# Attention over 64 groups per core: other order of crossings and loads, a longer value ring, other PSUM banks

### What does this kernel compute?

```python
unary = inputs @ unary_w.T + unary_b
unary_weight = softmax(unary, axis=1).reshape(bs * n_head, -1, 1)
query = (inputs @ wq_w.T + wq_b).reshape(bs * n_head, -1, dph)      # key, value alike
mu_query = query - query.mean(axis=1, keepdims=True)                # mu_key alike
pair_weight = softmax(einsum('bnd,bmd->bnm', mu_query, mu_key) / sqrt(dph), axis=2)
attn = unary_weight + pair_weight
output = (attn @ value).reshape(bs, -1, attn_dim)
return output + inputs @ res_w.T + res_b
```

### What does the change do?

The DMA queue's program sends a slot's crossings ahead of its loads, and the crossed values two groups earlier into a ring of six. Odd output products of the double slots go to the first value bank instead of the projection bank. The first value pair of odd groups goes to the score banks. TensorE projects the slot's first query ahead of the first value product; VectorE centres it ahead of the second reciprocal, and takes both token sums earlier in the slot. Two constants are read through the output tile, since the ring needs their room.

```diff
-        ... QK_RING, V_RING, ... = ... 4, 4, ...
+        ... QK_RING, V_RING, ... = ... 4, 6, ...
-        wvru = sb("wvru", [E, VRU])
-        b_row = sb("b_row", [1, VRU])
+        b_row = o_sb[0:1, 0, :, :].rearrange("p b a -> p (b a)")[:, 0:VRU]
+        wvru = o_sb[:, 1, :, :].rearrange("p b a -> p (b a)")[:, 0:VRU]
+        first_value_bank = vru_banks[:, 0:BANK]
         def value_banks(u, pair):
-            return s_banks if u < SPAN and pair == 1 else vru_banks
+            if u < SPAN:
+                return s_banks if pair == 1 else vru_banks
+            return s_banks if u % 2 == 1 and pair == 0 else vru_banks
         def output_bank(d):
...
-            return qk_bank if d % 2 == 1 and d < SINGLE - 7 else o_bank
+            return first_value_bank if d % 2 == 1 and d < SINGLE - 7 else o_bank
         # SyncE
             for s in range(0, SINGLE, 2):
-                if s >= 4:
-                    token_values(s - 5)
-                for t in (s + SPAN + X_RING, s + SPAN + X_RING + 1):
-                    if exists(t):
-                        load_on(t)
+                if s >= 2:
+                    token_values(s - 3)
...
                 cross(s)
                 cross(s + 1)
+                for t in (s + SPAN + X_RING, s + SPAN + X_RING + 1):
+                    if exists(t):
+                        load_on(t)
             for s in range(SINGLE, GROUPS + 7):
-                if s % 2 == 0 and exists(s - 5):
-                    token_values(s - 5)
+                if s % 2 == 0 and exists(s - 3):
+                    token_values(s - 3)
         # VectorE, double slots
+                wait(dve, offset_ready, span(s))
+                centre(s, QUERY)
                 if exists(ca):
                     inverse(ca, 1)
-                wait(dve, offset_ready, span(s))
-                centre(s, QUERY)
+                if s > 0 and exists(s + SPAN + 2):
+                    sums(s + SPAN + 2)
                 values(ua, 0)
...
                 values(ub, 0)
                 if s == 0:
                     sums(SPAN)
-                elif exists(s + SPAN + 2):
-                    sums(s + SPAN + 2)
+                elif exists(s + SPAN + 3):
+                    sums(s + SPAN + 3)
                 centre(s + 1, KEY)
                 values(ub, 1)
-                if s > 0 and exists(s + SPAN + 3):
-                    sums(s + SPAN + 3)
         # TensorE
             def values(u, pair):
                 wait(pe, lo_ready, u + 1)
-                wait(pe, vru_copied, 2 * u + pair - (u < SPAN))
+                if u < SPAN:
+                    wait(pe, vru_copied, 2 * u + pair - 1)
+                elif value_banks(u, pair) is vru_banks:
+                    pe.wait_ge(vru_copied, 2 * u + (pair if u % 2 == 0 else 0))
+                else:
+                    wait(pe, exp_done, 2 * (u - SPAN - 3))
+                    wait_copied(pe, u - SPAN - 6, 1)
             def scores(c):
...
+                elif c % 2 == 1:
+                    pe.wait_ge(vru_copied, min(2 * (c + 2 + SPAN) + 1, 2 * GROUPS))
                 elif c >= 4:
-                    wait_copied(pe, min(c - 4, SINGLE - 7), 1)
-                elif c % 2 == 1:
-                    pe.wait_ge(vru_copied, 2 * SPAN)
+                    wait_copied(pe, c - 4, 1)
             def weighted(d):
...
+                if output_bank(d) is first_value_bank:
+                    pe.wait_ge(vru_copied, 2 * (d + 7 + SPAN))
                 if output_bank(d) is qk_bank:
-                    pe.wait_ge(qk_copied, min(2 * (d + 7), 2 * GROUPS))
+                    pe.wait_ge(qk_copied, 2 * GROUPS)
         # TensorE, double slots
                     weighted(s - 6)
+                project(s, QUERY)
+                wait(pe, o_copied, s - 6)
                 values(ua, 0)
-                wait(pe, o_copied, s - 6)
-                project(s, QUERY)
```

More of the change, by code:

```diff
@@ L64, in sem @@
             return ctx.enter_context(nc.semaphore(name))
-        X_RING, SPLIT_RING, VR_RING, QK_RING, V_RING, ATTN_RING, ROW_RING, OUT_RING = 6, SPAN + 3, SPAN + 10, 4, 4, 4, 4, 3
+        X_RING, SPLIT_RING, VR_RING, QK_RING, V_RING, ATTN_RING, ROW_RING, OUT_RING = 6, SPAN + 3, SPAN + 10, 4, 6, 4, 4, 3
         ident = sb("ident", [128, 128])
@@ L244, in token_values @@
                         sp.dma_start(v[half(h), to:to + n, g, :, :],
-                                     vr[half(g), of:of + n, h, :, :]).then_inc(v_crossed[(t + 1) // 2 % 2], DMA)
+                                     vr[half(g), of:of + n, h, :, :]).then_inc(v_crossed[(t + 1) // 2 % (V_RING // 2)], DMA)
             def store(e):
@@ L727, in weighted @@
             def weighted(d):
-                pe.wait_ge(v_crossed[(d + 1) // 2 % 2], NH * NH * DMA * ((d + 1) // V_RING + 1))
+                pe.wait_ge(v_crossed[(d + 1) // 2 % (V_RING // 2)], NH * NH * DMA * ((d + 1) // V_RING + 1))
                 wait(pe, o_copied, d if SINGLE - 7 <= d < GROUPS - 6 else d - 1)
+                if output_bank(d) is first_value_bank:
+                    pe.wait_ge(vru_copied, 2 * (d + 7 + SPAN))
                 if output_bank(d) is qk_bank:
-                    pe.wait_ge(qk_copied, min(2 * (d + 7), 2 * GROUPS))
+                    pe.wait_ge(qk_copied, 2 * GROUPS)
                 for b in range(GROUP):
```

### What does the profiler show before the change?

The page is one execution under the profiler, slowest core; times in us unless marked ns, Lnnn a source line. Parts: engine busy times, 40 slices in busy tenths (PEclk is TensorE's granted clock), DMA queues, the critical chain, the costliest instruction groups (busy, mean ns, idle before and its releaser), DMA issues.

```text
span 440.6 us, 13541 instructions; the slowest of 8 cores (436.6 to 440.6 us)
## 1 busy us (share of the span) xinstructions
PE 417.2 (95%) x4828; PEld 358.8 (81%) x4828; DVE 359.3 (82%) x818; ACT 298.2 (68%) x1342; POOL 300.4 (68%) x581
## 2 busy tenths in 40 slices
PE   8876899999999999999999999999999999999994
PEld 7754688888888888888988888888888888777874
DVE  4872788888889988888889888998898888776793
ACT  4953356877766667877666677776666776678781
POOL 4920668867776788767776887767778877367760
PEclk9996889999999999999999999999999999999997
DMA  7415356677756776776666578766665455555574
GB/s 190 130 47 136 77 110 148 173 192 170 162 133 171 170 171 180 190 183 135 148 187 170 165 173 193 189 158 138 177 173 155 120 144 132 134 145 148 143 197 140
DMA packets 105012, 68.26 MB, mean 155 GB/s; under 512 B 71921, under 2 KB 88562, under 8 KB 104946
## 3 DMA queue, kind: packets, MB, share of 16 engines
q1 hardware_dynamic: 104946, 67.40, 60.8%
HBM read 17.04 MB, written 16.78 MB: 77 GB/s over the span
## 4 chain that ended last, share of the span: by engine, by line
PE 77%; DVE 13%; ACT 3%; DMA 3%; SPq 2%; issue 1%; POOL 0%; DVEq 0%; POOLq 0%
PE qk_bank L664 9%; PE vru_banks L675 7%; PE o_bank L738 6%; PE t_banks L716 6%; PE qk_bank L666 6%; PE qk_bank L665 6%; PE s_banks L695 5%; PE qk_bank L738 5%; PE vru_banks L676 5%; PE vru_banks L677 5%; PE s_banks L716 5%; PE t_banks L695 5%; DVE qk L463 4%; ACT attn L390 3%; DVE vr L479 3%; DVE neg_max L492 3%
## 5 line engine op out<-in xcount | busy, mean ns | idle before, releaser
L324 POOL TENSOR_SCALAR attn<-attn,row_inv,unary 128x128 f32<-128x128 f32 x504 | 217.8, 449 | 113.8 <-DVE row_inv L498 102.3
L390 ACT ACTIVATE attn<-s_banks,neg_max 128x128 f32<-128x128 f32 x256 | 90.4, 381 | 85.0 <-DVE neg_max L492 84.9
L463 DVE TENSOR_TENSOR qk<-qk_bank,offset 128x512 f32<-128x512 f32 x128 | 88.2, 689 | 36.4 <-PE qk_bank L666 35.1
L479 DVE TENSOR_TENSOR vr<-vru_banks,bvru 128x512 f32<-128x512 f32 x120 | 82.7, 689 | 10.7 <-PE vru_banks L677 8.9
L313 POOL TENSOR_TENSOR x_lo<-x_in,x_hi 128x512 fp32r<-128x512 f32 x64 | 80.7, 1283 | 13.5 <-ACT x_hi L366 13.5
L390 ACT ACTIVATE attn<-t_banks,neg_max 128x128 f32<-128x128 f32 x216 | 77.4, 434 | 6.5 <-DVE neg_max L492 6.5
L675 PE MATMUL vru_banks<-wvru_hi,x_lo 128*128 128x258 f32 x240 | 74.6, 311 | 3.1 <-DVE u_logit L485 2.4
L676 PE MATMUL vru_banks<-wvru_lo,x_hi 128*128 128x258 f32 x240 | 68.7, 286 | 0.0
L677 PE MATMUL vru_banks<-wvru_hi,x_hi 128*128 128x258 f32 x240 | 68.6, 286 | 0.0
L664 PE MATMUL qk_bank<-x_hi,wqk_lo 128*128 128x512 f32 x128 | 61.7, 482 | 5.0 <-DVE qk L463 3.3
L675 PEld LDWEIGHTS vru_banks<-wvru_hi,x_lo 128*128 128x128 f32 x240 | 46.0, 192 | 21.1 <-issue 15.1
(11 more groups left out here) (91 smaller groups left out, 722.7 us busy)
## 6 DMA issues: line engine op xcount, KB each, us to landing
x_in<-x SPq DMA_DIRECT2D x64, 256.0 KB, 4.0
qk<-qk SPq DMA_DIRECT2D x128, 128.0 KB, 3.0
out<-o_sb SPq DMA_DIRECT2D x64, 256.0 KB, 3.9
v<-vr SPq DMA_DIRECT2D x124, 128.0 KB, 2.7
v<-vr SPq DMA_DIRECT2D x8, 64.0 KB, 2.1
wvru<-w_vru SPq DMA_DIRECT2D x1, 129.0 KB, 2.1
wqk<-w_qk SPq DMA_DIRECT2D x1, 128.0 KB, 5.5
b_row<-b_vru SPq DMA_DIRECT2D x1, 1.0 KB
```

Source lines behind the costliest of these rows:

```text
L324: last = nc.gpsimd.tensor_scalar(attn[:, c % ATTN_RING, g, b, :], attn[:, c % ATTN_RING, g, b, :], row_inv[:, c % ROW_RING, g, b:b + 1], u ...
L390: last = nc.scalar.activation(attn[:, c % ATTN_RING, g, b, :], score_banks(c)[:, g * BANK + b * N:g * BANK + (b + 1) * N], ACT.Exp, bias=n ...
L463: nc.vector.tensor_tensor(qk[:, s % QK_RING, which, :, 0:NH + 1:2, :].rearrange("p b g f -> p g b f"), qk_bank[:, :].rearrange("p (b g f) ...
L479: nc.vector.tensor_tensor(vr[:, (u + 1) % VR_RING, :, batches, :].rearrange("p c b d -> p b c d"), by_bank[:, :, 0:VR].rearrange("p k (c d ...
```

### How fast was the old version?

| what | value |
|---|---|
| median of 3 runs | 441.9 us (441.06 to 466.97) |
| profiled execution, own time | 442.37 us |
| its span, slowest of 8 cores | 440.6 us (436.6 to 440.6) |
| busy: TensorE, its weight loads | 417.2 us (95%), 358.8 us (81%) |
| busy: VectorE, ScalarE, GpSimd | 359.3 us (82%), 298.2 us (68%), 300.4 us (68%) |
| chain that ended last, by engine | TensorE 77%, VectorE 13%, ScalarE 3%, DMA 3%, DMA queue 2% |
| VectorE's longest wait in total | centring, for projections: 35.1 us, 92 times, longest 1.7 us |

### What did the forecast say?

The prediction took TensorE as the body's limit, though with a pause of about 0.3 us a slot while VectorE copies the value bank. It summed 441.9 - 7 - 4 - 2 - 1 = 428 us, said 429, range 419 to 440.

### Faster or slower?

The kernel now needs 5.0% less time.

The changed kernel takes 419.47 us (median of 4 runs, 419.14 to 420.68) against 441.91 us: a ratio of 0.9503 (95% interval 0.9476 to 0.953), 22.4 us less. The forecast was 429 us, with a range of 419 to 440: the side was right, the gain is 1.7 times the 13 us that were forecast.

A forecast was written before the change was run, and what follows sets the result against it.

The forecast's parts named there:

- The crossing, forecast 4 us: Fill: TensorE stood 4.82 us for a crossing sent late behind loads; crossing first should give back about 4 us.
- The clock, forecast 1 us: Fill: granted clock is 0.6 in the slice after the long stop; a shorter stop should save an estimated 1 us.
- The centring, forecast 2 us: Fill: 2.20 us wait at 55.17 for a centring behind a reciprocal of unfinished exponentials; centring first saves about 2 us.
- The body, forecast 7 us: Double slots: TensorE's pause of 0.3 us before the next value product goes; over 25 slots, 7 us.
- The last eight groups, forecast unchanged: End of the kernel: the last eight groups hardly change, so no gain was counted.
- The way to the other side: Body: score banks free only about 9.3 us into the slot, fill's gain lost, 444 us; slower given 0.09.
- The sum: Whole kernel: 441.9 - 7 - 4 - 2 - 1 = 428 us, stated as 429 us.

### Why was the prediction right in its side and low in its size?

**The main cause.** The fill, the first slots up to the even running of the body, gained 12.7 of the 22 us. Before, the first crossing of queries and keys left the DMA queue behind loads that waited for token sums; TensorE stood 4.82 us for it and then worked the next slot at the low clock. With the crossings put ahead of the loads and nothing else changed, the kernel took 433.24 us in place of 441.89, 8.65 us of the 22.4. The other two parts of the change alone gave 10.1 us (banks and orders of work, 2.5 us of it in the slot behind the stop) and 3.45 us (values crossed earlier). The forecast was too low since it priced the clock at 1 us, where that slot alone gave 3.4, and the drain at nothing, where it gave some 3 us or more.

**The crossing, forecast 4 us.** Right, and a little low: put first alone, it brought the first scores 4.9 us nearer to the product of the token sums (13.96 to 9.06 us). With the new banks and orders it was 6.5 us; for these 1.6 us the prediction had no term.

**The clock, forecast 1 us.** This is the term that was mis-sized. Behind the stop the granted clock was 0.52 from 37 to 47 us, about the lower of its two levels (1.2 of 2.4 GHz), TensorE was busy 9.50 of those 10 us, and the slot behind the first scores took 12.48 us. With the crossing early the clock stayed at 1.00 and the slot took 9.07 us in an otherwise unchanged kernel: 3.4 us. With most of the stop filled by matmuls that do nothing, and the crossing as late as ever, the clock stayed at 1.00 on seven of eight cores and the slot took the same 9.07 us; on the eighth, the slowest, a stop of 2.02 us was left, the clock fell, and the slot took 10.26 us. This stop was thus paid twice, 4.9 us and then 3.4; the row of clocks on the page before showed it, and the estimate took only a sliver of it. The Trainium skill, page "TensorE: Matmul & The Clock Gate", Part 1, says that an idle array is gated to 1.2 GHz and a busy one gets 2.4 GHz; the trace agrees, with 0.52 behind the stop of 4.82 us and 1.00 without it.

**The centring, forecast 2 us.** The prediction took the wait of 2.20 us in the second slot, for a centring that stood behind a reciprocal. The slot gained 1.96 us and the wait fell to 0.44 us, but the size came out right by luck. Most of it is the clock again. On one core of the kernel before the clock stayed up behind the same wait. That core's wait and slot, then the slot on the slowest core (stretch, length, busy time and count of TensorE, its weight loads, VectorE, ScalarE, GpSimd, granted clock, DMA share, GB/s):

```profile
55.95 0.50 PE L664 MATMUL qk_bank<-x_hi,wqk_lo 128*128 128x512 f32 x1 [2.19 <-DVE qk L463]
```

```profile
50.09:61.77 11.68, 9.46 (x77) 7.76 (x76) 9.70 (x23) 7.81 (x36) 9.01 (x19) 1.00 0.56 114
```

```profile
49.30:62.28 12.98, 10.75 (x77) 9.14 (x77) 9.71 (x23) 7.83 (x36) 10.41 (x20) 0.87 0.47 102
```

By these two cores, 1.3 us of the 1.96 is the low clock, and the shorter wait is worth 0.7 us (11.68 to 11.02), since a pause of 0.50 us for a crossing and one of 0.60 us for logits came in its place. At a clock of 1.00 the slot took 11.61 us with VectorE's old order put back and 11.53 with the odd value pair put back in its old banks: either one brings most of the 0.7 us back, and both changes are needed.

**The body, forecast 7 us.** Measured 6.64 us, and this size too came out right by luck. The sum took a pause of 0.3 us ahead of the odd group's value product for every slot; 0.53 us between starts, from which it was read, stands in one slot of 24, and the mean was 0.33 us, against 0.23 after. Counted to the start of the second value matmul (0.525 and 0.349 us) it was worth 0.18 us a slot, 4.2 us in all. With the odd group's first value pair back in the value banks and the rest as changed, the pause returned and the body lost 3.35 us; with VectorE's old order put back it lost 2.1 us. The rest came from places that the prediction had not counted; what the odd output's new bank and the earlier projection are worth by themselves was not tried. The Trainium skill, page "Perfetto Trace Analysis", section "Matmuls", advises to rotate independent products through different PSUM banks, so that copying one out overlaps the next product; the trace agrees, with a mean distance of 0.33 us in the same bank and 0.23 in another.

**The last eight groups, forecast unchanged.** Wrong: 4.48 us on the slowest cores, about 3 us on most. TensorE's list of waits before had 3.3 us, in two pieces, for crossed values at the output product; the prediction did not ask where they lay. They were in the drain, where nothing hides a wait: the values of the last groups stood in the DMA queue behind stores, for which the queue waited 8.2 us in all from 405 us on. With the values crossed two groups earlier and nothing else changed, both waits went and the kernel took 438.44 us, 3.45 us less.

**The way to the other side.** The prediction feared that the score banks come free for the odd value pair only 9.3 us into a slot, behind sixteen exponentials and two copies. ScalarE in the changed kernel, the two copies of the slot that starts at 187.07:

```profile
194.49 1.16 ACT L388 COPY attn_t<-s_banks 128x512 f32<-128x512 f32 x2
```

They end at 195.65, 8.6 us into the slot, and the value product starts at 195.91: 0.26 us to spare. The dependence is there, the estimate of its time was 0.7 us too late in this slot; the distance ahead of this product is 0.23 to 0.24 us in all 24 slots of the body, so it cost nothing.

**The sum.** 7 + 4 + 2 + 1 was 14 us. By the stretches of the two slowest cores the first slot, with the clock, gave 2.9 us more than its 1 us, the way to the first scores 2.5 more, the drain 4.5 and the third slot 0.3 where the sum had nothing, and the body 0.4 less: 23.8 us. From this goes 2.1 us, since the slowest core after was that much late before the fill began; 21.7 us is the difference of the spans. The forecast of 14 us was thus short by the clock and the drain above all, and two of its four terms had the right size for another reason than the one given.

### What carries over to other kernels?

A queue whose program sends transfers in a fixed order makes a ready transfer wait for its predecessor's semaphore, as here for 8.65 us of the time: put first what the critical engine waits for, and let loads with slack follow. When a stop of TensorE is priced, read the granted clock behind it and price the slot at that clock as well. A pause read from one slot is not yet the pause of all slots: here it was 0.30 us in one and 0.10 us on average. A wait of 3 us in a total list may lie in the fill or in the drain, where it costs all of its length, as here 3.45 us: look up when it happens before it is dismissed as small. And read all cores, not only the slowest: one core whose clock stayed up showed what the clock costs without another run.

### What did the runs show of the hardware that was not expected?

The clock fell behind short stops too, but not on every core. With the crossings first, a wait of 2.19 us at 47 us was followed by about 3 us at matmul distances of 0.21 us in place of 0.12 on the slowest core; six of the eight cores had a granted clock of 0.87 in that slot, and one with the same wait of 2.19 us kept 1.00. In the kernel before seven cores had 0.87 there and one, with 2.19 us too, 1.00. With matmuls put into the long stop, the 2.02 us that were left on one core were followed by 4 us at 0.57, and the 1.64 us on another by 1.00. With the value pair back, pauses of 0.74 and 1.06 us, one soon after the other, were followed by 2 us at 0.50 on the slowest core; four cores had 0.86 in that slot and the other four, with the same two pauses, 1.00. In the changed kernel one core had 0.86 and a slot of 12.57 us, two others with nearly the same pauses 1.00 and slots of 11.0. Pauses of 1.1 to 1.6 us with VectorE's old order left the clock at 1.00 on all eight. What decides it is not shown.

The prologue differs from core to core by 2 us in one and the same execution. In the changed kernel's profile the product of the token sums starts at 22.4 to 22.8 us on five cores and at 24.8 to 24.9 on the other three. On those three the first value matmuls still ran at distances of 0.21 us until about 11 us; on the other five they ran at 0.12 us from the first ones, at 7 us, on. The metric takes the slowest core. Here the late start cost it little, since a core that was on time lost 1.5 us in its second slot by the clock and ended only 0.2 us before the slowest (418.7 and 418.9 us).
